# Edge lists and the first layer's normalisation in one block, in a four-layer graph network kernel

## The diff under test

The first and the second block become one. VectorE normalises all of x straight after it has found the items' node tiles, and works the gathered lists afterwards; the scans of the masks come last. Each group of five tiles of x has a semaphore of its own. The loads of the weight, of `attn` and of `gate` stand among the loads of x. The gathered lists lie in `acc` and no longer in `h`, which the normalisation now writes in the same block. GpSimd does its work on the node terms ahead of the work on the lists, and TensorE turns the lists after its 25 tiles.

```diff
-        loads = sem("loads", kept=True)
+        x_in = [sem(f"x_in{t}") for t in range(5)]
...
-        lists = flat(h[:])[0:IPB, 2048:6400]
+        lists = flat(acc[:])[0:IPB, 0:2112]
...
-        with nc.Block() as block:
-            @block.sync
-            def _(sp):
...
-            @block.gpsimd
-            def _(pool):
...
-                for b in range(BLOCKS):
-                    dve.wait_ge(lists_in[b], 32)
-                c.link(dve.tensor_copy(dst_ext, dst_ext_i))
-                cur = dst_ext[:, :, 1:P + 1]
...
-        def norm_tiles(dve, s, updates, copy_cols, finish, later=()):
+        def norm_tiles(dve, s, updates, copy_cols, finish, landed=None, later=()):
...
+                if landed:
+                    landed(t)
...
+                sp.dma_start(starts_i, io["tile_starts"].broadcast_to([NODE_TILES, EDGE_TILES])).then_inc(dst_loaded, 16)
+                for t in range(5):
+                    n = NODE_TILES // 5
+                    if t < 4:
+                        sp.dma_start(x[:, t * n:(t + 1) * n, :],
+                                     io["x"][t * n * P:(t + 1) * n * P, :].rearrange("(t p) f -> p t f", p=P)
+                                     ).then_inc(x_in[t], 16)
                 sp.dma_start(wbuf[:, :, 0:2], io["l0_w"]).then_inc(l0_loads, 16)
+                sp.dma_start(x[:, 20:24, :],
+                             io["x"][20 * P:24 * P, :].rearrange("(t p) f -> p t f", p=P)).then_inc(x_in[4], 16)
+                sp.wait_ge(conv_done, 1)
+                sp.dma_start(x[0:LAST_ROWS, NODE_TILES - 1, :], io["x"][(NODE_TILES - 1) * P:NODES, :]
+                             ).then_inc(x_in[4], 16)
                 sp.dma_start(attn[:], io["l0_attn"].broadcast_to([P, 6])).then_inc(l0_loads, 16)
                 sp.dma_start(gate[:], io["gate"]).then_inc(l0_loads, 16)
 
+                sp.wait_ge(tile_ready, 1)
+                with nc.allow_non_contiguous_dma(reason="440 numbers, once"):
+                    sp.dma_start(item_tile_d.rearrange("(b p) -> p b", b=BLOCKS), tile_of[:]).then_inc(tile_stored, 16)
+                sp.wait_ge(tile_stored, 16)
+                sp.dma_start(tile_col[:], item_tile_d.unsqueeze(0).broadcast_to([P, ITEMS])).then_inc(tile_back, 16)
+                sp.wait_ge(group_ready, 1)
+                with nc.allow_non_contiguous_dma(reason="440 numbers, once"):
+                    sp.dma_start(edge_tile_d.rearrange("(b p) -> p b", b=BLOCKS), group_i[:]).then_inc(edge_tile_stored, 16)
+                sp.wait_ge(edge_tile_stored, 16)
+                sp.wait_ge(rows_ready, 2)
+                for d, s in ((dst_rows_d, loc_b), (src_rows_d, lo_b)):
+                    sp.dma_start(d.rearrange("(b p e) -> p b e", b=BLOCKS, e=P), s).then_inc(rows_stored, 16)
                 sp.wait_ge(terms_made, 1)
...
                 sp.wait_ge(l0_loads, 48)
+                sp.wait_ge(rows_stored, 32)
...
             @block.gpsimd
             def _(pool):
-                pool.tensor_scalar(mask_rows[:, :, 1, :], lasts[:], -BIG, None, ALU.mult)
...
+                pool.wait_ge(group_ready, 1)
+                for b in range(BLOCKS):
+                    rows = bass.IndirectOffsetOnAxis(ap=group_i[:, b:b + 1], axis=0)
+                    pool.indirect_dma_start(dst_ext_i[:, b, :], None, io["dst_ext"], rows).then_inc(lists_in[b], 16)
+                    pool.indirect_dma_start(src_i[:, b, :], None, io["src_tiles"], rows).then_inc(lists_in[b], 16)
                 pool.memset(never, -BIG)
-                pool.tensor_copy(mask_rows[:, :, 0, :], starts[:]).then_inc(resets_ready, 1)
-                pool.tensor_tensor(loc_square, loc, loc, ALU.mult).then_inc(mask_steps, 1)
                 pool.tensor_copy(node_number, iota_i[0:1, :]).then_inc(mask_steps, 1)
                 pool.memset(edge_terms[:, 0:2, :, :], 1.0)
-                pool.tensor_copy(edge_terms[:, 2, :, :], loc)
+                pool.wait_ge(mask_steps, 1)
+                pool.tensor_tensor(node_square, node_number, node_number, ALU.mult).then_inc(mask_steps, 1)
                 pool.wait_ge(mask_steps, 2)
-                pool.tensor_copy(edge_terms[:, 3, :, :], loc_square).then_inc(mask_steps, 1)
-                pool.tensor_tensor(node_square, node_number, node_number, ALU.mult).then_inc(mask_steps, 1)
-                pool.wait_ge(mask_steps, 4)
-                pool.tensor_tensor(edge_terms[:, 4, :, :], loc_square, edge_terms[:, 3, :, :], ALU.subtract)
                 pool.tensor_copy(node_terms[:, 0, :], node_square).then_inc(mask_steps, 1)
                 pool.tensor_scalar(node_terms[:, 2, :], node_number, -2.0, None, ALU.mult)
                 pool.memset(node_terms[:, 3:5, :], 1.0)
+                pool.wait_ge(mask_steps, 3)
+                pool.tensor_tensor(node_terms[:, 1, :], node_square, node_terms[:, 0, :], ALU.subtract).then_inc(mask_steps, 1)
+                pool.wait_ge(cols_ready, 1)
+                pool.tensor_scalar(mask_rows[:, :, 1, :], lasts[:], -BIG, None, ALU.mult)
+                pool.tensor_copy(mask_rows[:, :, 0, :], starts[:]).then_inc(resets_ready, 1)
+                pool.tensor_tensor(loc_square, loc, loc, ALU.mult).then_inc(mask_steps, 1)
+                pool.tensor_copy(edge_terms[:, 2, :, :], loc)
                 pool.wait_ge(mask_steps, 5)
-                pool.tensor_tensor(node_terms[:, 1, :], node_square, node_terms[:, 0, :], ALU.subtract).then_inc(terms_made, 1)
-
-            @block.scalar
-            def _(act):
-                norm_rows(act, s0, keep=h)
-
-            @block.tensor
-            def _(pe):
-                pe.wait_ge(l0_loads, 48)
-                project(pe, s0, [(0, 0, 2)], keep=h)
+                pool.tensor_copy(edge_terms[:, 3, :, :], loc_square).then_inc(mask_steps, 1)
+                pool.wait_ge(mask_steps, 6)
+                pool.tensor_tensor(edge_terms[:, 4, :, :], loc_square, edge_terms[:, 3, :, :], ALU.subtract).then_inc(terms_made, 1)
 
             @block.vector
             def _(dve):
-                c = Chain(dve, "stage2_dve")
-                dve.wait_ge(resets_ready, 1)
-                for b in range(BLOCKS):
-                    c.mark(dve.tensor_tensor_scan(mask_rows[:, b, 2, :], mask_rows[:, b, 0, :], never, 0.0, ALU.add, ALU.max))
-                    c.mark(dve.tensor_tensor_scan(mask_rows[:, b, 3, ::-1], mask_rows[:, b, 1, ::-1], never, 0.0, ALU.add, ALU.max))
+                c = Chain(dve, "stage1_dve")
+                c.mark(dve.memset(ones[:], 1.0))
+                c.mark(dve.memset(eps_col[:], LN_EPS))
+                dve.memset(x[:, NODE_TILES - 1, :], 0.0).then_inc(conv_done, 1)
+                dve.wait_ge(consts_i, 4)
...
+                c.mark(dve.tensor_copy(tile_starts, starts_i))
                 dve.wait_ge(c.sem, c.n)
...
+                dve.sem_inc(group_ready, 1)
+                c.mark(dve.tensor_tensor(tile_onehot[:], tile_of[:].unsqueeze(2).broadcast_to([IPB, BLOCKS, NODE_TILES]),
+                                         iota_t[0:IPB, :].unsqueeze(1).broadcast_to([IPB, BLOCKS, NODE_TILES]), ALU.is_equal))
+                c.link(dve.tensor_scalar(base_of[:], tile_of[:], float(P), None, ALU.mult))
+                dve.wait_ge(c.sem, c.n)
+
+                def landed(t):
+                    if t % 5 == 0:
+                        dve.wait_ge(x_in[t // 5], 16 if t < 20 else 32)
 
                 def keep_z(t, slot, rnd):
                     dve.tensor_copy(z[:, bass.ds(t, 1), :].rearrange("p a k -> p (a k)"), bank[2 + slot][:, 0:2]
                                     ).then_inc(s0.out_free, 1)
-                norm_tiles(dve, s0, [], plain_cols(dve), keep_z)
+                norm_tiles(dve, s0, [], plain_cols(dve), keep_z, landed)
                 dve.wait_ge(s0.out_free, 2 + NODE_TILES)
                 dve.wait_ge(l0_loads, 48)
...
+                for b in range(BLOCKS):
+                    dve.wait_ge(lists_in[b], 32)
+                c.link(dve.tensor_copy(dst_ext, dst_ext_i))
...
+                c.link(dve.tensor_scalar(keeps[:], lasts[:], -1.0, 1.0, ALU.mult, ALU.add))
+                c.mark(dve.tensor_reduce(item_least[:, 0, :], starts[:], X_AXIS, ALU.min))
+                c.link(dve.tensor_reduce(item_least[:, 1, :], keeps[:], X_AXIS, ALU.min))
+                dve.sem_inc(cols_ready, 1)
+
+                for n, table in enumerate((dst_col, on_col, last_col, src_idx, hi_col)):
+                    dve.wait_ge(cols_used, n + 1)
+                    c.mark(dve.tensor_copy(table[:], bank[1 + n][:, 0:ITEMS]))
+                dve.wait_ge(cols_used, 6)
+                c.mark(dve.tensor_copy(starts_row[:], bank[6][0:1, 0:ITEMS]))
+                c.mark(dve.tensor_copy(keeps_row[:], bank[7][0:1, 0:ITEMS]))
+                dve.wait_ge(c.sem, c.n)
+                c.mark(dve.tensor_scalar(off_col[:], on_col[:], BIG, -BIG, ALU.mult, ALU.add))
+                dve.wait_ge(tile_back, 16)
+                c.link(dve.tensor_copy(item_tile[:], tile_col[0:1, :]))
```

(148 more changed lines are left out.)

## What the kernel has to compute

```python
h = jnp.maximum(_layernorm(x, axis=-1), 0.0)
x = x + _L0_gnn_ref(h, node_vec1, ..., src, dst, W, attn_l, attn_r, bias)

# in _L0_gnn_ref; W is 256 x 2
z = feat @ W
el = z @ attn_l
er = z @ attn_r
e = leaky_relu(el[edge_src] + er[edge_dst], 0.2)
...
out = segment_sum(alpha[:, None] * z[edge_src], edge_dst) + bias
return input * sigmoid(node_vec1 * relu(out[:, 0:1]) + relu(out[:, 1:2]))
```

## Baseline

| | us |
|---|---|
| median of 3 runs | 1856.59 |
| the profiled execution's own time | 1859.16 |
| its span in the trace | 1857.3 |
| VectorE's last instruction of the first block starts | 40.59 |
| VectorE's first scan of the second block starts | 43.87 |
| VectorE's first statistics of x start (second block) | 49.80 |
| first DMA issue of the third block | 85.60 |
| TensorE, VectorE, ScalarE, GpSimd busy in the whole span | 1420.1, 1381.2, 775.4, 1020.3 |

### Profiler output for the unedited kernel

How to read it: one execution, slowest core, us unless ns; L and a number is a source line. 1 busy time by engine, 2 the same in 40 slices (tenths; PEclk the granted TensorE clock), 3 DMA queues, 4 the chain that set the end, 5 groups by cost and what they waited for, 6 DMA issues and landing times. The chain is left out here.

```text
span 1857.3 us, 37577 instructions
## 1 busy us (share of the span) xinstructions
PE 1420.1 (76%) x8216; PEld 957.1 (52%) x8216; DVE 1381.2 (74%) x3601; ACT 775.4 (42%) x2476; POOL 1020.3 (55%) x1159
## 2 busy tenths in 40 slices
PE   1755528657787777786773789999999999999887
PEld 1655527534343333333342446676777777767642
DVE  4877777756555555555593876799999999999967
ACT  0433318441111111111152763465655565655555
POOL 3255500037777777777603707577777777777400
PEclk9555555788867787777786899999999999999995
DMA  4267610147777777777624426476766776677522
GB/s 90 54 177 190 187 50 8 40 145 231 219 216 223 227 225 221 217 218 230 198 91 86 115 88 177 131 194 190 198 191 190 194 194 190 193 194 194 148 77 87
DMA packets 324716, 301.31 MB, mean 162 GB/s; under 512 B 169198, under 2 KB 263721, under 8 KB 324544
## 3 DMA queue, kind: packets, MB, share of 16 engines
q1 hardware_dynamic: 265264, 165.22, 31.8%
q0 software_dynamic: 43472, 117.09, 23.2%
q10 hardware_dynamic: 15808, 17.04, 2.8%
HBM read 223.98 MB, written 75.14 MB: 161 GB/s over the span
## 5 line engine op out<-in xcount | busy, mean ns | idle before, releaser
L1958 POOL DMA_INDIRECT arena<-l_table,src_idx x440 | 466.4, 1060 | 214.8 <-issue 98.6
L1218 POOL DMA_INDIRECT arena<-gcn_table,arena x416 | 397.6, 956 | 288.5 <-POOLq L1076 157.9
L1330 PE MATMUL banks<-arena,onehot 128*128 x880 | 363.5, 545 | 150.6 <-DMA arena<-in_edge_attr 61.4
L1380 DVE TENSOR_TENSOR acc<-acc,banks 128x272 f32 x440 | 192.6, 438 | 211.8 <-PE banks L1330 204.2
L1330 PEld LDWEIGHTS banks<-arena,onehot 128*128 128x128 f32 x880 | 194.0, 249 | 291.9 <-issue 264.0
L2130 ACT ACTIVATE x<-banks 128x512 f32<-128x512 f32 (+1 forms) x233 | 138.2, 593 | 275.0 <-PE banks L2037 131.7
L1280 ACT ACTIVATE place_ring<-banks,ones 128x512 bf16<-128x512 f32 x110 | 75.6, 687 | 420.7 <-PE banks L1312 417.2
L2031 PE MATMUL banks<-xr_parts,place_ring 128*128 x1320 | 218.7, 276 | 16.5 <-DMA place_ring<-places_d 8.3
L2176 ACT ACTIVATE x<-arena,wbuf 128x64 f32<-128x64 f32 x880 | 222.3, 341 | 2.3 <-PE banks L2100 1.5
L2331 DVE TENSOR_TENSOR acc<-acc,banks 128x264 f32 x440 | 184.9, 420 | 25.0 <-DVE acc L2331 14.2
L2037 PE MATMUL banks<-arena,ident 128*128 128x260 f32 x660 | 199.8, 385 | 0.0
(11 more groups left out here) (397 smaller groups left out, 2347.8 us busy)
## 6 DMA issues: line engine op xcount, KB each, us to landing
onehots_d<-onehot SPq DMA_DIRECT2D x110, 256.0 KB, 2.7
onehot<-onehots_d SPq DMA_DIRECT2D x56, 256.0 KB
acc<-src_rows_d SPq DMA_DIRECT2D x110, 128.0 KB, 3.7
acc<-dst_rows_d SPq DMA_DIRECT2D x110, 128.0 KB, 4.3
places_d<-place_ring SPq DMA_DIRECT2D x110, 128.0 KB
place_ring<-places_d SPq DMA_DIRECT2D x110, 128.0 KB
place_ring<-attr_parts_d SPq DMA_DIRECT2D x440, 32.0 KB
x<-onehots_d SPq DMA_DIRECT2D x54, 256.0 KB
```

Source lines behind the costliest of these rows:

```text
L1218: pool.indirect_dma_start(edge_ring[:, e % ROWS_KEPT, 0:FEAT], None, gcn_table, bass.IndirectOffsetOnAxis(ap=edge_src[:, e:e + 1], axis=0) ...
L1330: pe.matmul(bank[u % ACC_BANKS][:, 0:GCN_COLS], onehot[:, u, :], edge_ring[:, bass.ds(slots_at[t % G], 1), :].rearrange("p a f -> p (a f)" ...
L1380: dve.tensor_tensor(into, into, bank[t % ACC_BANKS][:, 0:GCN_COLS], ALU.add).then_inc(added1, 1)
L1958: pool.indirect_dma_start(slots[:, t % SLOTS, :], None, l3_table, bass.IndirectOffsetOnAxis(ap=src_idx[:, t:t + 1], axis=0)).then_inc(rows ...
```

## A guess before measuring

VectorE was taken to set the pace where the change acts: first copy at 15 us, then 31.7, 17.1, 3.4, 5.5 and 0.6 us, so the third block starts near 73.3 instead of 85.6: 1844.4 us, between 1840.5 and 1850.

## Timing with the edit

The kernel needs nearly the same time, 0.32% less.

The changed kernel takes 1852.12 us (median of 13 executions, 1846.35 to 1852.94) against 1856.93 us before (13 executions beside them). The ratio of the two is estimated at 0.9968, 95% interval 0.9957 to 0.998: 5.9 us faster (0.32% of 1856.93), with 3.7 to 8.0 us as the interval; the two medians lie 4.8 us apart. The forecast was a gain of 12 us: 1844.4 us, with 1840.5 as the lower and 1850 as the upper bound. The profiled execution took 1852.12 us, its span is 1850.3 us.

A forecast was written before the change was run, and what follows sets the result against it.

The forecast's parts named there:

- first copy of turned columns at: Start of the normalisation's turned columns: first copy at 15 us, after the weight, `attn` and `gate` land at 14 us.
- from it to the last node part: Normalisation, from the first copy of turned columns: 31.7 us as in the kernel before, so it ends at 46.7.
- lists and tables: VectorE's work on the gathered lists after the normalisation: 17.1 us as before, ending at 63.8.
- scans: Eight mask scans on VectorE at about 0.42 us, without GpSimd beside them: 3.4 us, ending at 67.2.
- stores left open, and the block's end: After the scans: 880 KB of masks, no longer stored under the normalisation, 5.5 us; then 0.6 us for the block's end.
- block behind starts at: Third block: starts near 73.3 us instead of 85.6, with all later work unchanged.
- I take 14 us for those three: Loads of the weight, `attn` and `gate`, queued behind x, whose loads run until 12.5 us: taken as 14 us.
- The strongest way to the other side: Small loads queue behind slow small packets, TensorE starts near 24 us: 1858.8 us; slower by over 0.2% had chance 0.02.
- The other half of that case: End of the joined block in the counter-case: 10 us for the store instead of 5.5, plus 0.6; third block at 87.8.
- VectorE sets the pace: Claim that VectorE bounds the stretch where the change acts, after standing idle for 17.18 us until the gathered lists came.

## Afterwards

### Why the prediction was right about the direction, and twice too large

Main cause of the measured outcome: the change fills VectorE's wait of 17.2 us for the gathers, but TensorE then stands until `gate` has landed at 20.7 us, and VectorE idles 11.4 us behind it. With TensorE waiting for the weight alone, all else as in the changed kernel, the time was 13.9 us under the kernel before (1839.7 against 1854.4 beside it) instead of 5.9, and the block behind started at 70.0 us instead of 79.3. With the three small loads issued ahead of x it was 14.3 us under it (1840.1 us), and the block behind started at 69.5. The blocks joined, with VectorE's old order kept and the wait for the gathers left as it was, gained as much as the whole change: 5.9 us by the ratio in both.

The prediction summed the changed stage term by term ("the block behind" is the one that picks values for each edge; it started at 85.6 us before).

| term | forecast us | measured us |
|---|---|---|
| first copy of turned columns at | 15.0 | 21.45 |
| from it to the last node part | 31.7 | 31.7 |
| lists and tables | 17.1 | 17.6 |
| scans | 3.4 | 2.6 |
| stores left open, and the block's end | 6.1 | 5.9 |
| block behind starts at | 73.3 | 79.28 |

- **The step that failed: "I take 14 us for those three".** The three small loads queue behind x, and the prediction let them land 1.5 us after x's last bytes, which it put at 12.5 us. The weight landed at 11.7, but `gate` at 20.7, and TensorE waits for all three. This one term is 6.7 us too short, the first copy came 6.4 us late, and the block behind started 6.0 us later than forecast. The time was 7.7 us above the forecast (1852.12 against 1844.4); the 1.7 us between are less than the 6.6 us by which single executions of the changed kernel differ, and were not traced further.
- **What stood behind the late landing.** The same load took 2.3 us from issue to landing ahead of x, 10.7 us behind x and beside the gathers, and 7.6 us behind x with the gathers held back. So 2 to 3 us are the gathers', and about 5 us are its place in SyncE's queue. The trace narrows that place down. The wait at `gate` was for its last share alone: 46 of the 48 arrivals at the semaphore of the three loads (16 for each) had come by 16.1 us, and the last two came at 20.5 and 20.7, right behind the last one for x, at 20.3. x's last load has only 53 rows; they moved one after another until 15.3 us, 2.8 us past the 12.5 that the prediction took for x's end, and the last 8 of `gate`'s 128 rows behind them. With the gathers held back the last two came at 17.8 and 17.9, x's at 17.6. So the traces point to x's short last load rather than to the megabytes ahead of it. No run changed that load, so this isn't shown by an experiment, and what fills the 3.0 us (5.2 beside the gathers) from the last row to the landing stays open. The Trainium skill, "DMA: Bandwidth & Descriptors", section "Queues, rings and completion order", says that a transfer's semaphore write lands only after every earlier write of that DMA engine, across its queues. By that rule a load waits for gathers of another queue too, and the trace fits: holding the gathers back brought its landing 1.8 to 3.1 us nearer to its issue.
- **The strongest way to the other side named this queue.** The prediction's own counter-case put TensorE's start near 24 us by the 12.5 us that a store of 440 numbers took beside the gathers, but gave a slower kernel a chance of only 0.02: the true start, 20.7, lay two thirds of the way from 14 to 24. The other half of that case, 10.6 us for the stores and the block's end, didn't come: they took 5.9.
- **The 31.7 us held, but "VectorE sets the pace" did not hold for the normalisation.** From the first copy to the last node part it took 31.7 us before, in the changed kernel, with TensorE waiting for the weight alone and with the small loads ahead of x, the last two beside x's last rows and the gathers. No contention showed in it. The pace, though, isn't VectorE's alone: where it has half the work, at the last tiles, it waits for TensorE and the copies still come 1.17 us apart, as in the middle (the rows are in the last section). The sum didn't suffer, since it took the 31.7 us whole.
- **Two small terms missed in opposite directions.** The eight scans took 2.6 us and not 3.4, since they start 0.32 us apart though each lasts 0.40; lists and tables took 17.6 and not 17.1.
- **Not said apart in the prediction: what merging gives and what the new order gives.** With the blocks merged and VectorE's old order kept, the kernel gained as much as the whole change (ratio 0.9968 in both), and the block behind even started 1.9 us earlier (77.36 against 79.28), in an execution whose gathers landed 2.6 us earlier than before the change. The new order fills the wait of 17.2 us, then gives back 10.9 at `gate` (a wait of 11.4 before the first copy instead of 0.5) and 5.4 at the stores of the masks, which the old order hid under the normalisation (5.9 us from the last scan to the block behind, where 0.5 followed the last node part). Of that store, 2.3 us went away when its landing was waited for a block later; the issue of the stores, 2.9 us, stayed. Only with `gate` out of the way is the new order worth its trouble: the block behind starts at 70.0 instead of 77.4.

### What to carry to other kernels

When work is moved into a wait, list everything that the moved work itself needs, and give each of those loads a landing time from a row, not a guess: a 12.5 KB load behind 3.1 MB took 10.7 us here, and 2.3 us ahead of it. Look at the load just in front as well: here one of 53 rows, a remainder, moved row by row, and the traces point to it. Wait with one semaphore for what the first instruction needs (the weight) and with another for what comes later (`gate` isn't used in this block at all). And try the parts of such a change alone: here the kernel with the joined block and the old order had the whole measured gain, and the reordering paid only once its own new wait was removed.

### What the runs showed of the hardware that was not expected

Scans on VectorE were three times slower in places while GpSimd worked. VectorE's timeline of the kernel before, then two rows of GpSimd's, then VectorE's of the changed kernel, where GpSimd is idle by then:

```profile
43.87 1.26 DVE L686 TENSOR_TENSOR_SCAN arena<-arena 110x128 f32<-110x128 f32 x1 [2.90 <-POOL arena L656]
...
46.05 1.45 DVE L686 TENSOR_TENSOR_SCAN arena<-arena 110x128 f32<-110x128 f32 x1
```

```profile
43.81 1.03 POOL L657 TENSOR_TENSOR arena<-xr_parts 110x512 f32<-110x512 f32 x1
...
45.16 0.94 POOL L659 MEMSET arena<- 110x1024 bf16 x1
```

```profile
71.46 0.40 DVE L674 TENSOR_TENSOR_SCAN arena<-arena 110x128 f32<-110x128 f32 x1
```

The eight took 5.7 us before (43.87 to 49.56) and 2.6 us after. Three were slow, 1.26 to 1.45 us, each beside a copy or a product of GpSimd's over 110x512 numbers; two of 0.39 us ran beside a memset, which reads nothing. All eight have two inputs in SBUF. The Trainium skill, "SBUF — State Buffer", section "SBUF: two separate sides", says that a VectorE instruction with two inputs in SBUF and a GpSimd instruction that reads SBUF exclude each other on the port pair that they share; the trace fits that, the memset included, and no run here tried it alone.

The granted TensorE clock made no difference to the normalisation. The windows of the kernel before (53 to 85 us) and of the changed kernel (21 to 53 us), with busy us of PE, PEld, DVE, ACT and POOL, the granted clock, the DMA share and GB/s:

```profile
53.00:85.00 32.00, 29.92 (x150) 29.16 (x148) 27.62 (x145) 18.07 (x45) 0.00 (x0) 0.50 0.13 40
```

```profile
21.00:53.00 32.00, 29.88 (x150) 29.31 (x149) 27.60 (x145) 17.71 (x44) 0.00 (x0) 1.00 0.07 9
```

At a granted clock of 0.50 (1.2 GHz) and of 1.00 (2.4 GHz) the stage is the same to 0.1 us, and TensorE's busy time too. That isn't because VectorE alone sets the pace. Between 24 and 45 us of the changed kernel TensorE shows no gap (busy 21.00 of 21.00 us) and VectorE is busy for 20.38. VectorE's copies at the last tiles, where the statistics are done:

```profile
47.22 0.42 DVE L371 COPY arena<-banks 128x256 f32<-128x256 f32 x1 [0.30 <-PE banks L357]
...
48.39 0.42 DVE L371 COPY arena<-banks 128x256 f32<-128x256 f32 x1 [0.37 <-PE banks L357]
```

They are 1.17 us apart, as in the middle of the stage (39.01 and 40.18), though VectorE is busy for only 2.69 of the 5.40 us from 45.6. So TensorE, or the exchange between the two engines, sets the pace of a tile; no run divides these.
